# Causal mask of two key blocks: from TensorE mask products to zeros that GpSimd writes into the exps

**Profiler page.** One profiled execution on the slowest core, in us unless ns is written; L12 is line 12 of the kernel. 1 busy time (PEld: TensorE's weight loads), 2 busy tenths in 40 slices (PEclk: granted clock), 3 DMA queues, 4 the chain that ended last, 5 costly groups with the idle time before them and its releaser, 6 DMA issues. The chain is left out here.

```text
span 1063.1 us, 19682 instructions
## 1 busy us (share of the span) xinstructions
PE 843.7 (79%) x6110; PEld 497.2 (47%) x6110; DVE 817.7 (77%) x1506; ACT 643.3 (61%) x1208; POOL 416.9 (39%) x384
## 2 busy tenths in 40 slices
PE   0178999999999984789988698499999997267566
PEld 0044555555555532355555453376666665122233
DVE  4676888888888785577888654648888888869887
ACT  4145877877877763656664264765555547268680
POOL 4734666667667110344454300333333330000056
PEclk9998999999999985899999889598998998579877
DMA  9335444444434300000000020000000000000013
GB/s 311 84 83 146 93 94 96 97 87 95 103 83 95 72 1 1 1 1 1 1 0 1 15 77 7 1 1 2 2 1 0 0 1 1 1 0 1 0 41 118
DMA packets 109573, 48.14 MB, mean 45 GB/s; under 512 B 73272, under 2 KB 104632, under 8 KB 109512
## 3 DMA queue, kind: packets, MB, share of 16 engines
q1 hardware_dynamic: 43464, 43.19, 14.4%
q10 hardware_dynamic: 66048, 4.20, 3.8%
HBM read 34.26 MB, written 12.58 MB: 44 GB/s over the span
## 5 line engine op out<-in xcount | busy, mean ns | idle before, releaser
L566 ACT ACTIVATE probs<-ps_exp,tile_scale 128x512 f32<-128x512 f32 x320 | 209.6, 683 | 84.6 <-PE ps_exp L627 80.8
L374 DVE TENSOR_REDUCE rowmax<-ps_max 128x2 f32<-128x256 f32 (+3 forms) x256 | 199.6, 806 | 26.3 <-PE ps_max L611 25.2
L609 PE MATMUL ps_max<-ks,qs 96*128 96x384 f16 (+3 forms) x512 | 132.0, 315 | 59.6 <-DMA ks<-scratch 52.5
L626 PE MATMUL ps_exp<-qs,ks 98*128 98x384 f16 (+3 forms) x512 | 137.7, 309 | 8.4 <-ACT probs L566 8.2
L1074 POOL TENSOR_TENSOR square<-relu 128x512 f32<-128x512 f32 x64 | 77.1, 1208 | 100.0 <-ACT relu L1042 95.7
L1594 ACT ACTIVATE gate_sb<-c_g,a_t 128x128 f32<-128x128 f32 x256 | 73.2, 369 | 62.0 <-PE c_g L1788 61.7
L611 PE MATMUL ps_max<-mask_qk,ident 128*128 128x128 bf16 x512 | 105.3, 228 | 0.0
L627 PE MATMUL ps_exp<-mask_kq,ident 128*128 128x128 bf16 x512 | 98.0, 223 | 0.0
L609 PEld LDWEIGHTS ps_max<-ks,qs 96*128 96x128 f16 x512 | 51.1, 101 | 93.8 <-issue 51.8
L640 PE MATMUL ps_out<-probs,vs 128*32 128x512 f32 (+3 forms) x1024 | 90.9, 450 | 2.6 <-issue 1.5
L626 PEld LDWEIGHTS ps_exp<-qs,ks 98*128 98x128 f16 x512 | 50.7, 99 | 89.5 <-issue 41.7
(11 more groups left out here) (341 smaller groups left out, 1944.4 us busy)
## 6 DMA issues: line engine op xcount, KB each, us to landing
scratch<-parts SPq DMA_DIRECT2D x32, 256.0 KB, 2.0
qs<-scratch SPq DMA_DIRECT2D x64, 128.0 KB, 3.4
c_sb<-in_ctx SPq DMA_DIRECT2D x8, 512.0 KB, 8.8
x_sb<-in_x SPq DMA_DIRECT2D x8, 512.0 KB, 8.8
vs<-in_ctx ACTq DMA_DIRECT2D x32, 128.0 KB, 3.9
ks<-scratch SPq DMA_DIRECT2D x32, 128.0 KB, 3.5
ks<-scratch SPq DMA_DIRECT2D x64, 64.0 KB, 3.3
out<-x_sb SPq DMA_DIRECT2D x8, 512.0 KB, 2.9
```

The lines of the kernel that those rows point to most:

```text
L374: nc.vector.tensor_reduce(rowmax[:, t.slot2, :].rearrange("p (g i) -> p g i", i=QB)[:, 2 * h:2 * h + 2, i], ps_max[n % 2][:, :, 0:P * (i + ...
L566: nc.scalar.activation(probs[:, prob_slot(t, e), :], ps_exp[e % 2][:], ACT.Exp, scale=tile_scale[:, t.slot:t.slot + 1]).then_inc(exp_done, 1)
L609: nc.tensor.matmul(o, qs[0:MAX_AT, t.slot, g, P * i:P * (i + 1)], ks[0:MAX_AT, t.slot, g, 0:P * (i + 1)], start=True, stop=False)
L626: nc.tensor.matmul(o, ks[:, t.slot, g, P * j:P * (j + 1)], qs[:, t.slot, g, P * j:POS], start=True, stop=False)
```

**Old kernel.**

- median of 3 runs: 1061.0 us (1057.87 to 1063.94)
- the profiled execution: time, span: 1064.79 us, 1063.1 us
- busy of the span: TensorE, its weight loads: 79%, 47%
- VectorE, ScalarE, GpSimd: 77%, 61%, 39%
- from 200 to 250 us: TensorE, VectorE, ScalarE, GpSimd busy: 48.87, 43.05, 39.96, 33.73 us of 50
- granted clock there: 1.00

**Reference program.**

```python
scores = jnp.einsum('bhqd,bhkd->bhqk', qh, kh) * scale
causal = jnp.tril(jnp.ones((s, s), dtype=bool))
scores = jnp.where(causal[None, None], scores, jnp.finfo(scores.dtype).min)
attn = jax.nn.softmax(scores, axis=-1)
out = jnp.einsum('bhqk,bhkd->bhqd', attn, vh)
```

**Change tried.** The exp units of key blocks 0 and 2 get no mask product. GpSimd instead writes zeros behind the query, in the diagonal block of the finished exps, by three `affine_select` instructions for each tile: for the four units of key block 0 in two pairs (2 x 128 elements on each partition) and for the two units of key block 2 together (4 x 128 elements). `weigh` waits for the first two ahead of key block 0, and for the third ahead of key block 2. In the loop, waits for the exps stand ahead of `add_out` and inside `rotate`.

```diff
+        CLEARED = (0, 2)
+        CLEARS = 3
+        PV_CLEARED = {0: 2, 3: 3}
...
                 nc.gpsimd.tensor_tensor(r[:, :, 0], a[:, :, 0], b[:, :, 1], ALU.add).then_inc(rot_steps, 1)
+                if not isinstance(t.it, int):
+                    wait(pool, exp_done, t.plus(-5).times(NE, NE))
                 nc.gpsimd.tensor_tensor(r[:, :, 1], a[:, :, 1], b[:, :, 0], ALU.add).then_inc(rot_steps, 1)
...
+            def clear(t, n):
+
+                e = (0, 2, NE - 2)[n]
+                if isinstance(t.it, int):
+                    wait(pool, exp_done, t.times(NE, e + 2))
+                s = prob_slot(t, e)
+                if n < 2:
+                    here = probs[:, s:s + 2, 0:P]
+                else:
+                    here = probs[:, s:s + 2, :].rearrange("p a (b c) -> p (a b) c", b=2)[:, :, 0:P]
+                nc.gpsimd.affine_select(out=here, in_=here, compare_op=ALU.is_ge, fill=0.0, base=0,
+                                        pattern=[[0, 2 if n < 2 else 4], [1, P]], channel_multiplier=-1).then_inc(diag_cleared, 1)
+
             def add_out(t):
 
+                if not isinstance(t.it, int):
+                    wait(pool, exp_done, t.plus(1).times(NE, TH))
                 wait(pool, att_steps, t.times(ATT_STEPS, 2))
...
                 if POOL_OUT == 0 and t.plus(-1).inside():
                     add_out(t.plus(-1))
+                if t.inside():
+                    clear(t, 0)
+                    clear(t, 1)
                 if t.plus(5).inside():
                     rotate(t.plus(5))
+                if t.inside():
+                    clear(t, 2)
...
-                    nc.tensor.matmul(o, ks[:, t.slot, g, P * j:P * (j + 1)], qs[:, t.slot, g, P * j:POS], start=True, stop=False)
-                    last = nc.tensor.matmul(o[:, 0:P], ident16[:], mask_kq[:], start=False, stop=True)
+                    last = nc.tensor.matmul(o, ks[:, t.slot, g, P * j:P * (j + 1)], qs[:, t.slot, g, P * j:POS], start=True, stop=(j in CLEARED))
+                    if j not in CLEARED:
+                        last = nc.tensor.matmul(o[:, 0:P], ident16[:], mask_kq[:], start=False, stop=True)
...
                 wait(pe, exp_done, t.times(NE, PV_NEEDS[k]))
+                if k in PV_CLEARED:
+                    wait(pe, diag_cleared, t.times(CLEARS, PV_CLEARED[k]))
```

More of the change, by code:

```diff
@@ L236, in attention @@
         scored = m.sem("scored")
+        diag_cleared = m.sem("diag_cleared")
         exp_done = m.sem("exp_done")
```

**After the run.** New time over old: 1.0515, so slower.

| | before | after |
|---|---|---|
| median | 1062.47 us (1057.87 to 1064.0, 4 runs) | 1115.68 us (1113.91 to 1116.25, 4 runs) |
| span of the profiled execution | 1063.1 us | 1112.2 us |
| 100 to 350 us: TensorE, VectorE, ScalarE, GpSimd busy, of 250 us | 244.00, 214.79, 199.13, 166.95 | 199.16, 180.07, 169.82, 168.67 |

The ratio of the runs is 1.0515, 95% interval 1.0488 to 1.0542 (the two medians of the table give 1.050): slower by 53 us. All of it lies in the attention. The first and the last `att_n` (one a tile) stood at 83.9 and 407.4 us, now they stand at 83.3 and 456.8 us, so the end of the attention comes 49.4 us later, and the spans differ by 49.1.

The account below looks back on a forecast made before the run. TensorE was taken to set attention's pace until late GpSimd clears close a ring: 3.09 + 1.57 + 1.0 + 5.94 less 0.36 = 11.24 us against 9.83. Counted as 1.1 us over 31 tiles, 34 us: 1094 us, range 1074 to 1112.

Parts of the forecast that it names:

- the third clear: GpSimd's clear for key block 2: it follows the rotation and should end just before the last weighted sum wants it.
- the ring: In attention, TensorE, VectorE and GpSimd wait on each other from tile to tile: 11.24 us a tile against 9.83.
- last weighted sum to residual sum: From the last weighted sum of tile t-1 to GpSimd's add_out: 3.09 us.
- residual sum to the first clear: GpSimd's add_out of tile t-1, ahead of the clears of tile t: 1.57 us.
- two clears, and the semaphore: GpSimd's two clears ahead of the first weighted sum: 1.0 us, from an estimated 0.5 each.
- first to last weighted sum: TensorE's stretch within a tile: 5.94 us, less 0.36 for 6 masks.
- the discount: VectorE, with more slack, may shorten the turn of the sums, so 1.1 us a tile was counted.
- the last step: From the loss per tile to the whole time: 1.1 us over 31 tiles, 34 us, giving 1094 us.
- The other side: Clears short, add_out earlier, TensorE not waiting: 15 us saved, 1046 us; chance of faster 0.07.
- TensorE sets the pace alone: In attention TensorE sets the pace, 9.83 us a tile; 8 masks fewer save 0.48 us a tile at most.

**Why the prediction had the direction and one of two waits right, and the size wrong.**

The change takes mask products from TensorE and has GpSimd write the zeros instead; 1094 us were predicted, 1074 to 1112 as the range, and 1115.7 us were measured.

**The main cause.** TensorE works in order and waits for clears that stand too late in GpSimd's list. Two moves in that list, with all of the clears kept, took the time from 1115.7 to 1067.3 us, 48 of the 53 us lost. Placing the two clears of key block 0 ahead of the residual sum gave 36.5 us back alone; placing the wait for the last exps behind the rotation, directly ahead of the third clear, gave 16.4 us alone.

**What held.** That the clears of key block 0 come behind the residual sum of the tile before, and that this closes a ring through TensorE, VectorE and GpSimd, was the prediction's mechanism. It adds the ring up from four stretches of one tile, and three of them came out nearly as said:

| part of the ring, us a tile | predicted | measured in the changed kernel |
|---|---|---|
| last weighted sum to residual sum | 3.09 | 3.11 (234.71 to 237.82) |
| residual sum to the first clear | 1.57 | 1.50 (237.82 to 239.32) |
| two clears, and the semaphore | 1.0 | 0.82 (239.32 to 240.14) |
| first to last weighted sum | 5.58 | 6.45 (228.26 to 234.71) |
| sum | 11.24 | 11.88 |

**The first step that failed: the third clear.** The prediction said that it follows the rotation and should end just before the last weighted sum wants it. It overlooked what the diff puts inside the rotation: its last addition (0.84 us) waits in the loop for all ten exps of the tile. In the changed kernel that addition stood still for 1.62 us, until 233.23, the clear began at 234.02, and TensorE had waited 0.64 us for it when the sum started at 234.71. With the wait moved out of the rotation the stretch from first to last weighted sum took 5.79 us (223.62 to 229.41), so the late clear made about 0.66 of the 0.87 us that this term was short.

The other 0.21 us is a size: for six mask products fewer the prediction took 0.36 us off the 5.94 of the kernel before, and 0.15 came. Without masks and clears the stretch took 5.83 and 6.03 us in two tiles, so there too it did not fall to 5.58. The two clears with their semaphore were priced 0.18 us too high. That the predicted tile, 11.24 us, lies so near the 11.13 of the kernel with the wait moved is therefore luck in part.

**The second: the discount.** The predicted tile was 1.41 us longer than before; from that the prediction took 0.3 off, since VectorE, with more slack, might shorten the turn of the weighted sums. It did not: 3.11 us from the last weighted sum to the residual sum, against 3.09 before. VectorE was idle (1.14 us ahead of its transpose of the rotated heads), but it was idle for that same late addition, and its row maxima and the transpose of the sums come behind. With the wait out of the rotation the turn still took 3.02 us (229.41 to 232.43), since VectorE then waited 0.49 us for scores of TensorE ahead of that transpose. An engine with more idle time is no faster where the wait lies ahead of it in its own list.

The sum's excess, 0.64 us, and the discount of 0.31 make 0.95 us a tile in the steady stretch. Over the whole attention the loss is less than steady state times tiles: 50 us over the 31 distances between residual sums, 1.61 a tile, where those from 100 to 350 us lost 1.94 (11.83 against 9.89 on the mean). Part of the reason shows in the changed kernel: only the 20 tiles of the loop have the wait inside the rotation. In the 12 outside it the wait stands directly ahead of the third clear, the rotation's last addition does not stand still, and seven of the distances there are 11.03 to 11.05 us, against 11.86 to 11.89 in the loop. Two rows of the changed kernel, outside the loop:

```profile
362.05 0.84 POOL L491 TENSOR_TENSOR rot<-rot_a,rot_b 128x256 f32<-128x256 f32 x1
...
363.80 0.63 POOL L509 TENSOR_SCALAR_AFFINE_SELECT probs<-probs 128x512 f32<-128x512 f32 x1 [0.91 <-ACT probs L594]
```

A slip is in the last step as well: 31 times 1.1 us is 34, and 1061 and 34 make 1095, not 1094.

**The other side was smaller than priced.** As the strongest way to a faster kernel the prediction gave 15 us, to 1046 us, if TensorE did not wait. With these masks left out and no clears at all, the kernel took 1056.5 us against 1061.0: 4.5 us. The step that failed here is that TensorE sets the pace alone; its 244.00 busy us in 250 do not show that. What TensorE saved became waits of its own: from 100 to 350 us VectorE had waited only 9.5 us for TensorE's scores, and without the masks that fell to 2.3, while TensorE's weight loads waited 19.0 us for VectorE's row maxima instead of 5.0 and 28.5 us for ScalarE's exps instead of 17.0. The Trainium skill (Perfetto Trace Analysis, "Identifying the Most-Contended Engine") says that TensorE's busy share is not a good measure of how near it is to its limit, because pipelined instructions look smaller in the trace. The trace agrees that the share says little of it: without eight mask products a tile TensorE was still busy 240.98 us in 250.

**What is left.** With both moves the kernel is still 10.8 us above the one without masks and clears, so the exchange, done this way, loses 6 us against the masks (1067.3 against 1061.0, ratio 1.0031 to 1.0077), which cost 4.5. In its steady state GpSimd stands idle 1.35 us a tile until ScalarE's exps are there, then clears, and the residual sum behind the clears starts about 0.3 us later after the reciprocal than before (0.36 against 0.07 us). How much of the 10.8 us is this order, how much the clears themselves, and how much the two one-element additions that carry the waits, 0.19 us each, was not separated.

**What to carry to other kernels.**

Work moved to an engine with much idle time cannot be priced until its place in that engine's list is known: write down what stands ahead of it, the waits included, when its input is ready and when the consumer wants it, and put it into the idle stretch that ends before that moment. A wait put on a neighbouring instruction, because it is handy there, holds that instruction and all that wait for it; look for who reads its result. The Trainium skill (Perfetto Trace Analysis, "Optimization Strategy") advises to find the gaps of the engine that matters, the semaphore that ends them and the instruction that raises it, and to make that one start sooner or finish faster. Here that was worth 48 us: both gaps of TensorE ended on GpSimd, and GpSimd had idle time of its own just before.

**What the runs showed of the hardware.**

The select on GpSimd was cheaper than a proportional guess: 0.29 us for 128 elements on each partition in the kernel before (one instruction), 0.41 for 256 and 0.63 for 512 in the changed one, so about 0.11 us for each 128 more and, as an estimate from these three, 0.18 us that do not depend on the size. An addition of one element on each partition took 0.19 us.

```profile
L509 POOL TENSOR_SCALAR_AFFINE_SELECT probs<-probs 128x256 f32<-128x256 f32 x42 | 16.1, 407 | 0.0
...
L509 POOL TENSOR_SCALAR_AFFINE_SELECT probs<-probs 128x512 f32<-128x512 f32 x21 | 13.3, 634 | 1.8 <-ACT probs L594 1.8
```

These are groups of the changed kernel from 100 to 350 us: busy us, mean ns, and idle time before.
